# Two tiles of a matrix row in one transfer in phases 2 and 3, with the pieces of a turned row issued one per tile and later steps moved

**Trace summary.** One profiled execution on the slowest core, in us unless ns is written; L12 is line 12 of the kernel. 1 busy time (PEld: TensorE's weight loads), 2 busy tenths in 40 slices (PEclk: granted clock), 3 DMA queues, 4 the chain that ended last, 5 costly groups with the idle time before them and its releaser, 6 DMA issues.

```text
span 2152.6 us, 26116 instructions
## 1 busy us (share of the span) xinstructions
PE 2122.9 (99%) x9352; PEld 1741.4 (81%) x9352; DVE 1741.7 (81%) x1805; ACT 1557.1 (72%) x2197; POOL 83.0 (4%) x24
## 2 busy tenths in 40 slices
PE   8999999999999999999999999999999999999998
PEld 6888888888888888888888778777787878888886
DVE  7988777867575756766668998999998888989987
ACT  7888676756564645656657796967987887887876
POOL 0000000000000000000000000000000020220202
PEclk9999999999999999999999999999999999999999
DMA  9999797887786776888779999999999999999996
GB/s 389 409 409 367 239 339 252 292 281 256 252 279 196 243 227 195 267 279 282 259 259 393 365 406 349 410 352 354 409 390 368 395 398 387 409 389 389 408 393 264
DMA packets 216434, 710.35 MB, mean 330 GB/s; under 512 B 26352, under 2 KB 55408, under 8 KB 209264
## 3 DMA queue, kind: packets, MB, share of 16 engines
q1 hardware_dynamic: 215728, 708.42, 90.8%
q10 hardware_dynamic: 576, 0.26, 0.0%
HBM read 692.85 MB, written 4.19 MB: 324 GB/s over the span
## 4 chain that ended last, share of the span: by engine, by line
PE 86%; DVE 4%; DMA 4%; ACT 3%; issue 2%; SPq 1%; POOLq 0%; POOL 0%; ACTq 0%; DVEq 0%
PE acc L820 85%; DVE raw_r L718 3%; DMA raw<-AT 2%; ACT hi L523 1%; DMA raw<-A 1%; ACT below L503 1%; PE acc L789 1%; DVE stats L628 1%; DMA feats<-w_lo 0%; ACT w_hi L497 0%; SPq L403 0%; SPq L381 0%; ACT feats_r L509 0%; DVE below L618 0%; DVE below L623 0%
## 5 line engine op out<-in xcount | busy, mean ns | idle before, releaser
L718 DVE TENSOR_TENSOR raw_r<-raw,hi 128x1024 fp32r<-128x1024 f32 x1312 | 1540.4, 1220 | 195.1 <-ACT hi L523 125.7
L523 ACT ACTIVATE hi<-raw 128x1024 fp32r<-128x1024 f32 x800 | 832.7, 1058 | 253.2 <-DMA raw<-A 133.0
L520 ACT ACTIVATE hi<-raw 128x1024 fp32r<-128x1024 f32 x512 | 535.4, 1049 | 60.8 <-DMA raw<-AT 38.7
L820 PE MATMUL acc<-raw_r,feats_r 128*128 128x512 f32 x1704 | 529.8, 392 | 11.1 <-DVE raw_r L718 10.7
L820 PE MATMUL acc<-hi,feats_r 128*128 128x512 f32 x1704 | 526.0, 390 | 2.0 <-ACT hi L523 2.0
L820 PE MATMUL acc<-hi,y_r 128*128 128x512 f32 x1704 | 525.0, 389 | 0.0
L820 PE MATMUL acc<-hi,w_hi_r 128*128 128x512 f32 x1360 | 393.4, 391 | 7.5 <-ACT hi L520 7.5
L820 PE MATMUL acc<-raw_r,w_hi_r 128*128 128x512 f32 x1360 | 392.9, 390 | 0.4 <-DVE raw_r L718 0.3
L820 PE MATMUL acc<-hi,w_lo_r 128*128 128x512 f32 x1360 | 392.4, 390 | 0.0
L820 PEld LDWEIGHTS acc<-raw_r,feats_r 128*128 128x128 f32 x1704 | 315.5, 188 | 92.7 <-DVE raw_r L718 30.3
L820 PEld LDWEIGHTS acc<-hi,feats_r 128*128 128x128 f32 x1704 | 319.3, 188 | 71.1 <-ACT hi L523 4.5
(11 more groups left out here) (67 smaller groups left out, 243.3 us busy)
## 6 DMA issues: line engine op xcount, KB each, us to landing
raw<-AT SPq DMA_DIRECT2D x690, 512.0 KB, 5.3
raw<-A SPq DMA_DIRECT2D x512, 512.0 KB, 7.5
raw<-AT SPq DMA_DIRECT2D x55, 1024.0 KB, 10.9
feats<-x SPq DMA_DIRECT2D x16, 256.0 KB, 11.1
turn<-below SPq DMA_DIRECT2D x112, 32.0 KB, 4.3
out<-below SPq DMA_DIRECT2D x7, 512.0 KB, 7.5
feats<-turn SPq DMA_DIRECT2D x64, 32.0 KB, 4.3
feats<-w_lo SPq DMA_DIRECT2D x64, 32.0 KB, 4.3
```

What stands on the lines that cost most here:

```text
L520: act.activation(slot(hi, n, HI_RING), slot(raw, n, RAW_RING), ACT.Copy, accum_out=deg_parts[:, unit.row, at:at + 1]).then_inc(hi_ready, 1)
L523: act.activation(slot(hi, n, HI_RING), slot(raw, n, RAW_RING), ACT.Copy).then_inc(hi_ready, 1)
L718: dve.tensor_tensor(slot(lo, n, RAW_RING), slot(raw, n, RAW_RING), slot(hi, n, HI_RING).bitcast(F32), ALU.subtract).then_inc(lo_ready, 1)
L820: done = pe.matmul(acc[into][:, h, :], w, tile[:, h * BANK:(h + 1) * BANK], start=start, stop=False, skip_group_check=True)
```

**Starting point.**

| what | value |
|---|---|
| time, median of 3 runs | 2154.8 us (2152.11 to 2155.17) |
| the profiled execution: time / span | 2154.43 us / 2152.6 us |
| TensorE busy | 2122.9 us (99%) in 9352 matmuls |
| VectorE busy | 1741.7 us (81%) |
| ScalarE busy | 1557.1 us (72%) |
| moved by DMA | 710.35 MB, mean 330 GB/s |
| granted TensorE clock over the span | 0.999 |

**Task.**

```python
# x: (8192, 128), adj: (8192, 8192), f32; weight 128x128, d_list and filt 3x8192
def _L0_gnn_ref(x, d_list, U, Vt, weight, filt, bias):      # U = Vt = adj
    xw = x @ weight
    Vxw = Vt @ xw
    scale = jnp.sum(d_list * filt * d_list, axis=0)
    out = U @ (scale[:, None] * Vxw)
    return out + bias

def _L1_gnn_ref(X, H):                                      # H = adj
    msg = jnp.matmul(H.T, X)
    inv_deg = 1.0 / H.sum(axis=0)
    inv_deg = jnp.where(jnp.isinf(inv_deg), 0.0, inv_deg)
    return msg * inv_deg[:, None]

x = _layernorm(x + _L0_gnn_ref(x, d_list, adj, adj, weight, filt, bias), axis=-1)
x = _layernorm(x + _L1_gnn_ref(x, adj), axis=-1)
```

**Modification.** In phases 2 and 3 two neighbouring tiles of a row (units u and u + 1) come by one transfer of 1024 KB, as two tiles side by side already do in part of phase 1. The pieces of a turned row are issued one per unit instead of two, and the steps around them move to other places in the loop. The store of the last row but one goes behind the loop.

```diff
@@ -89,8 +89,11 @@
     for g, (phase, rows, J, dual) in enumerate(groups):
         for u in range(UNITS):
             for k, I in enumerate(rows):
-                wide = len(rows) == 2 and (g, u) != (0, 0)
-                units.append(Unit(g, phase, I, J, u, dual, k + 1 if wide else 0))
+                if phase > 1:
+                    of_transfer = u % 2 + 1
+                else:
+                    of_transfer = k + 1 if len(rows) == 2 and (g, u) != (0, 0) else 0
+                units.append(Unit(g, phase, I, J, u, dual, of_transfer))
     return units
 
 
@@ -322,18 +325,18 @@
         LAST = NC - 1
 
         COPY, TURN, TAKE = 6, 5, 12
-        KEEP, SIDE_SQUARE, SIDE_SWAP, FOLD = 14, 16, 24, 32
-        SQUARED, SWAPPED = 6, 14
-        SCALE_MSG, ADD = 22, {2: 20, 3: 25}
+        KEEP, SIDE_SQUARE, SIDE_SWAP, FOLD = 10, 12, 22, 38
+        SQUARED, SWAPPED = 6, 18
+        SCALE_MSG, ADD = 33, {2: 32, 3: 35}
         STATS = {kind: (at + 1, at + 2) for kind, at in ADD.items()}
         MOMENTS = {kind: last + 1 for kind, (_, last) in STATS.items()}
         SHIFT = {kind: at + 11 for kind, at in MOMENTS.items()}
         NORM = {kind: at + 9 for kind, at in SHIFT.items()}
         ROUND, LOWER = NORM[2] + 3, NORM[2] + 4
-        STORE = NORM[3] + 13
-        PIECES_A_UNIT = 2
+        STORE = NORM[3] + 12
+        PIECES_A_UNIT = 1
         X_AGAIN = begins[1, 3]
-        LAST_HALVES = ends[1, NC - 1] + 38
+        LAST_HALVES = ends[1, NC - 1] + 42
         lasting_before[LAST_HALVES] = LAST
         DEG = ends[1, NC - 1] + 2 * UNITS
 
@@ -365,6 +368,10 @@
                 sp.dma_start(by_row(feats, c)[:, tiles, :], x_chunks[c][:, tiles, :]).then_inc(x_loaded[c][h], 16)
 
             load_x(1, 0)
+            def store(c):
+                sp.wait_ge(normed, norm_no(3, c) + 1)
+                sp.dma_start(out_chunks[c], rows_of(c)).then_inc(stored, 16)
+
             def piece(into, source, k):
 
                 a, b = divmod(k, SQUARES)
@@ -378,9 +385,14 @@
                     at, cols = (n % RAW_RING) * CHUNK, unit.row * CHUNK
                     if n + slots > RAW_RING:
                         sp.wait_ge(unit_done, n + slots - RAW_RING)
-                    sp.dma_start(raw[:, at:at + slots * CHUNK],
-                                 matrix[unit.chunk, unit.u, :, cols:cols + slots * CHUNK]
-                                 ).then_inc(raw_loaded[n % RAW_RING], 16)
+                    into = raw[:, at:at + slots * CHUNK]
+                    if unit.phase == 1:
+                        source = matrix[unit.chunk, unit.u, :, cols:cols + slots * CHUNK]
+                    else:
+                        into = into.rearrange("p (u n) -> p u n", u=slots)
+                        source = matrix[unit.chunk, unit.u:unit.u + slots, :, cols:cols + CHUNK
+                                        ].rearrange("u p n -> p u n")
+                    sp.dma_start(into, source).then_inc(raw_loaded[n % RAW_RING], 16)
                 if n == 1:
                     load_x(1, 1)
                 if unit.phase == 1 and unit.row == 0 and unit.u in (3, 5) and unit.chunk:
@@ -413,8 +425,8 @@
                     sp.dma_start(rows_of(0), x_chunks[0]).then_inc(x_again, 16)
                 c = due(3, n, STORE)
                 if c is not None:
-                    sp.wait_ge(normed, norm_no(3, c) + 1)
-                    sp.dma_start(out_chunks[c], rows_of(c)).then_inc(stored, 16)
+                    store(c)
+            store(LAST - 1)
             for k, tiles in enumerate(PARTS):
                 sp.wait_ge(part_normed, k + 1)
                 if k == len(PARTS) - 1:
```

**After the run.** Change in run time: +0.36%.

The changed kernel takes 2162.65 us (median of 7 runs, 2158.67 to 2165.72) against 2154.33 us (7 runs): a ratio of 1.0036, with a 95% interval of 1.0026 to 1.0047. It is slower by 8 us. The profiled execution took 2165.72 us, with a span of 2163.9 us; it is the longest of the seven, so the trace shows some 3 us more loss than the medians.

The account below looks back on a forecast made before the run. The prediction took TensorE to bound the kernel, running empty about 25 us in phases 2 and 3; two thirds back gave 2154.8 - 17 = 2138 us, range 2130 to 2149 us.

Parts of the forecast that it names:

- some 25 us could be won: Phases 2 and 3, 1240 to 2100 us: 29, 76 and 7 matmuls lacking against TensorE's full rate, together about 25 us.
- The 8 us that the forecast left to VectorE's and ScalarE's steps at row ends: Row ends: of the 25 us, two thirds (17 us) were expected back; VectorE's and ScalarE's steps would keep the rest.
- the reason why TensorE ran empty: Beside turned rows' pieces: one queue issues a load and two pieces in 1.72 us per tile; loads fall behind 0.36 us.
- SyncE was relieved as forecast: Beside pieces after the change: one load and two pieces per two tiles, 1.72 us of issuing against TensorE's 2.72 us.
- phase 1's 409 GB/s: Phase 1: paired transfers already feed TensorE without a gap at 409 GB/s.
- The bytes stay the same: Transfers of the changed kernel: the change leaves the bytes moved as they were.
- The way to slower that the forecast named: Fifteen turned rows: pairs land in 10.9 us against 7.5; each row stalls 1.36 us more, 2175 us; slower 0.08.
- 17 were forecast for the whole change: Phases 2 and 3: two thirds of the 25 us in which TensorE ran empty expected back, 17 us.

**Why the prediction was wrong.**

The main cause of the slower time: in phases 2 and 3 the DMA engines are about as full as TensorE, and the pieces of a turned row slow the loads beside them; how much depends on their order in the queue. With paired loads the pieces still go out two at a time to the same half of the partitions, as before the change, and now beside sixteen tiles of a row in place of eight. With the same kernel and only the order of the pieces changed, so that two neighbours write to different halves, it took 2143 to 2145 us in place of 2162.7. With single loads, pieces two by two beside eight tiles took 2152.9 us, two by two beside sixteen 2158.7 us, and one at a time beside sixteen 2141.5 us.

- That some 25 us could be won, the matmuls missing from phases 2 and 3, was right. With no pieces in those phases the kernel took 2128.6 us, 25.3 us under the 2153.9 us of the kernel before. The 8 us that the forecast left to VectorE's and ScalarE's steps at row ends were won too, with those steps in place.
- The step that failed is the reason why TensorE ran empty: the forecast took it from SyncE, which issues a load and two pieces in 1.72 us for every 1.36 us of TensorE, and put what the pieces cost the DMA engines at nothing. SyncE was relieved as forecast: beside a row's pieces it waited for a place in the ring for 0.6 us of 12 before and for 6.4 us of 18 after. The loads came no faster. In phase 3 the DMA engines' share was 1.03 before and after; loads alone moved at 410 GB/s, with pieces beside them at 359 GB/s before and 365 GB/s after, for 16 and 28 us a row. Where SyncE's issuing stayed as in the changed kernel and only the order of writing changed, 18 us came back. The pieces cost DMA time; relieving the issue by itself gave nothing.
- The forecast took phase 1's 409 GB/s as proof that paired loads feed TensorE without a gap, with pieces or without. It is about the most that the DMA engines moved in the stretches read here (409 to 411): 1.28 us a tile against TensorE's 1.36. That leaves 5 us for each row of 64 tiles in phase 3. In the rows read, pieces and store took 4.9 us of it before (3.5 + 1.4) and 6.9 us after (4.4 + 2.5); rows of 87.7 and 88.0 us before became rows of 88.8 us, where TensorE alone needs 87.0.
- "The bytes stay the same" was true and did not help. The same 16 pieces cost a row 2.8 us one at a time and 4.4 us in the changed kernel. The pairing of loads was taken as free, but a unit that has no load of its own no longer parts two pieces.
- The way to slower that the forecast named, a lead that shrinks because a pair lands late and frees two places at once, has at most a small part in it. Paired loads alone took 2152.3 us against 2154.9, and without pieces paired and single loads took 2128.6 and 2128.0 us; with the pieces two by two beside sixteen tiles paired loads took 2162.7 and single ones 2158.7 us, 4 us of difference.
- The other parts of the change did help: pieces one per unit with later steps, on single loads, took 2141.5 us, 13.4 us under the kernel before, where 17 were forecast for the whole change. Later steps alone gave 2 us, and one piece per unit in place of two 11.4 us more.

The Trainium skill, "SBUF — State Buffer", section "Door 1: The DMA port swizzle", says that partitions 0 to 63 reach only 8 of the 16 ports by which DMA enters SBUF, and 64 to 127 the other 8. The runs agree as far as halves go: writing neighbours to different halves gave back 18 us. No run here shows the ports themselves or which DMA engines carried a piece, or tests two pieces back to back on other splits of the partitions.

Left open: single loads with pieces two by two took 2158.7 us, the changed kernel 2162.7 us. The 4 us between them were not traced to one thing; the longer hold-up at a store (2.5 us against 1.4 in the kernel before) was seen, not tested. It is not slow by itself: with neighbours written to different halves a store held the loads up by 2.3 us, and that kernel took 2143.3 us. Nor was it tested whether, before the change, SyncE's issuing held phase 2 up as well; in stretches with pieces there the DMA share was 0.99 to 1.01.

**What to carry to other kernels.**

Before relieving the queue that issues transfers, look at the DMA share and GB/s where the loads fall behind: if the engines are full at less than their usual rate, what matters is what runs beside the loads. Here small transfers between the partitions were cheapest one at a time between loads, or two by two with neighbours that write to different halves of the partitions (2141.5 and 2143.3 us). And a change that merges loads also changes what stands next to what in the queue: write that order down before summing.

**What the runs showed of the hardware.**

- Sixteen pieces write 512 KB, as much as one tile, which by itself takes 1.28 us. Beside loads they held them up by 2.8 us one at a time, by 2.8 us two by two on different halves of the partitions, and by 4.4 us two by two on one half (phase 3, paired loads in the last two, one row each).
- The order of the written partitions alone was worth 18 us of 2163 (2143.3 and 2144.8 us), while parting the partitions that are read as well made no difference that can be told.
- A paired load of 1024 KB as such brought little: 2.7 us with two pieces per unit as before, and nothing (2128.6 against 2128.0 us) without any.
